# Criss-cross attention: four of the next image's blocks move into the stretch that makes the attention weights

## Chip, cores and metric

One Trainium2 chip, one of its cores. The metric is the device time of one execution in microseconds; the median of a few executions is what counts.

## The reference

For each of 8 images of 512 channels and 96 x 96 pixels: three 1x1 convolutions give q and k (64 channels each) and v (512). Each pixel attends to the pixels of its own row and of its own column, in one softmax over both (a pixel does not see itself in its column). The output is gamma times the weighted sum of v, plus x.

```
q, k, v = conv1x1(x, wq) + bq, conv1x1(x, wk) + bk, conv1x1(x, wv) + bv
e_row = einsum('ncyx,ncyi->niyx', q, k)
e_col = where(diag, -1e30, einsum('ncyx,ncix->niyx', q, k))
a_row, a_col = split(softmax(concat([e_row, e_col], 1), 1))
out = gamma * (einsum('niyx,ncyi->ncyx', a_row, v) + einsum('niyx,ncix->ncyx', a_col, v)) + x
```

## The kernel before

**Numbers.** Values go through TensorE (PE) in f16 as a high and a low half; a product is three matmuls (high-high, high-low, low-high) into one sum. Transposes and energies are f32.

**Blocks.** An image is cut into 24 blocks of four rows (`NB`, `L`; 384 pixels). For a block of image `m`, `project` does the following. ACT issues the load of x two blocks ahead (`load_x`). DVE finds the block's largest value (`block_amax`), PE turns it (`turn_amax`), DVE makes powers of two (`block_powers`), PE spreads them over the partitions (`spread_scale`), DVE keeps them (`block_scale`), and ACT and DVE make the two halves of x (`split_hi`, `split_lo`). PE then projects q and k (`project_qk`, 12 matmuls), ACT keeps them (`keep_qk`); PE projects v in three parts (`project_v`, 12 matmuls each), ACT and DVE take the halves of v out of PSUM (`value_hi`, `value_lo`) and SP stores them in DRAM (`store_v`). PE makes the energies of the four rows (`row_energies`), DVE their maxima (`row_max`), ACT their exponentials (`row_exps`), SP stores these (`store_row_exp`).

**Weights.** When an image is projected, `weights(k, more)` makes its attention weights. First 24 column energies: POOL gathers q and k by column (line 391), DVE copies k (`column_k`, line 677), PE multiplies, DVE takes maxima, ACT exponentials. Then a chain of small instructions joins column and row statistics into two factors. Then 24 column units: POOL multiplies by the factor (line 397), PE makes four transposes (line 903), ACT writes the high half (line 533), DVE the low half (line 752). Then 24 row units: SP loads the stored exponentials into one of two buffers, POOL multiplies (line 408), PE transposes (line 919), ACT and DVE write the halves (lines 539, 764). PSUM has a ring of four banks for these units. The first block of the next image is scaled and split among the units.

**Steps.** The averages of image `k` are 192 steps: for each of four chunks of 128 channels (`g`) 24 column steps and 24 row steps. A step is 12 matmuls of 96 columns on one slot of values (line 856); SP loads the values, four slots (`VR`) ahead of their use. A column step is taken out of PSUM by ACT (even) or DVE (odd); a row step by DVE, which adds it; POOL adds x (loaded by SP, `load_res`) and SP stores the output. The first column steps of a chunk overwrite the place of the previous chunk's output, so ACT and DVE wait until that has been stored (`chunk_stored`). PSUM has three banks for steps.

**Order.** Each engine runs its own list of instructions in order. The loop runs over `m` from 1 to 7: `weights(m - 1)`, then 24 slots (`slots`), each of which holds one block of image `m` and some steps of image `m - 1`. A chunk's column half is two slots of 12 steps, its row half four slots of 6. Within a slot `quarters` deals the steps to four places: after q and k, and after each part of v. Image 0 is projected without steps ahead of the loop, and the steps of image 7 stand alone behind it. SP's list holds the loads of values and of x, the stores of v, row exponentials and outputs, each behind its wait.

Of the kernel before, what the change touches and what calls it, by code (L numbers as in the profile page):

```python
# [16 lines left out]
S = 96  # L17
# [16 lines left out]
COL_SLOTS = 2  # L34
ROW_SLOTS = 4
STEPS = 2 * NB
# [4 lines left out]
def slots():  # L41

    b = 0
    for g in range(CH):
        for row, n in ((False, COL_SLOTS), (True, ROW_SLOTS)):
            for u in range(n):
                yield b, g, row, list(range(u * NB // n, (u + 1) * NB // n))
                b += 1


def quarters(steps):

    n = len(steps)
    cuts = [(q * n + 3) // 4 for q in range(5)]
    return [steps[cuts[q]:cuts[q + 1]] for q in range(4)]

# [7 lines left out]
def criss_cross(nc, x, wqkT, bqk, wvT, bv, gamma, out):  # L64
    ctx = ExitStack()
    with ctx:
# [67 lines left out]
        row_weight = [res[0:S, i, :] for i in range(2)]  # L134
# [22 lines left out]
        e_ps = [bank[i][0:S, 0:BL] for i in (3, 5, 6, 7)]  # L157

# [54 lines left out]
        s_rin = [sem(f"row_exp_loaded{i}") for i in range(2)]  # L213
# [41 lines left out]
        def _(sp):  # L255
# [58 lines left out]

            def project(m, b, parts):

                if b > 0:
                    store_row_exp(m, b - 1)
                for q, part in enumerate(parts):
                    for s in part:  # L320
                        step(*s)
                    if q > 0:
                        store_v(m, b, q - 1)
# [3 lines left out]
            def weights(k):  # L327
# [18 lines left out]
                for i in range(2, NB):  # L346
                    load_row_exp(i)
# [3 lines left out]
            with sp.Fori(1, N) as m:  # L351
                weights(m - 1)
                for b, g, row, js in slots():
                    project(m, b, quarters([(m - 1, g, row, j) for j in js]))
            weights(N - 1)
# [7 lines left out]
        def _(pool):  # L363
# [18 lines left out]
            def weights(k):  # L382
# [17 lines left out]
                for i in range(2):  # L400
                    pool.wait_ge(s_ost[i], k * (16 * CH * NB // RR) + 16 * SEED)
                    alone(pool)
                for i in range(NB):
                    pool.wait_ge(s_rin[i % 2], k * (8 * NB) + (i // 2 + 1) * 16)
                    alone(pool)
                    if i >= 2:
                        pool.wait_ge(s_rwT, k * NB + (i - 1))
                    pool.tensor_tensor(row_weight[i % 2].rearrange("p (l n) -> p l n", l=L),  # L408
                                       row_st[:, i % 2, :].rearrange("p (l n) -> p l n", l=L),
# [23 lines left out]
        def _(act):  # L433
# [32 lines left out]
            def row_exps(m, b):  # L466
                act.wait_ge(s_nmr, m * NB + (b + 1))
                ge(act, s_rst[b % 2], m * (8 * NB) + (b // 2) * 16)
                if b < 2:
                    ge(act, s_rw, m * NB)  # L470
# [20 lines left out]

            def project(m, b, parts):
                if b + XR < NB:
                    load_x(m, b + XR)
                if b > 0:
                    row_exps(m, b - 1)
                keep_qk(m, b)
                for q, part in enumerate(parts):
                    if q > 0:
                        value_hi(m, b, q - 1)  # L500
                    for s in part:
                        step(*s)
                    if q == 1 and b + 1 < NB:
                        split_hi(m, b + 1)
# [3 lines left out]
            def weights(k, more):  # L508
# [3 lines left out]
                for i in range(NB):  # L512
# [10 lines left out]
                    else:  # L523
                        act.wait_ge(s_csub, k * (NB // 2) + (i // 2 + 1))
                        part = col_exp[:, i * BL:(i + 1) * BL]
                        act.activation(part, part, ACT.Exp).then_inc(s_cexp, 1)
# [4 lines left out]
                for i in range(NB):  # L531
                    act.wait_ge(s_cwT, k * NB + (i + 1))
                    act.activation(colw_hi[:, i * L:(i + 1) * L, :], e_ps[i % 4].rearrange("p (l n) -> p l n", l=L),
# [427 lines left out]
```

## Time and profile before

| | |
|---|---|
| median of 3 runs | 4491.33 us |
| lowest, highest | 4490.31, 4500.2 us |
| the profiled execution | 4499.01 us |
| its span, first to last instruction | 4497.2 us |
| mean granted clock of TensorE, as a share of 2.4 GHz | 0.857 |
| busy PE, DVE, ACT, POOL | 87%, 57%, 42%, 30% of the span |
| moved | 971.36 MB, 216 GB/s over the span |

The time is that of the device; the span is what the profile shows of the same execution, 1.8 us less. Busy shares are means over stages of different kinds. A stretch is given in microseconds from the start of the span. PEclk is the granted clock as a share of 2.4 GHz; it has two levels, 1.00 and 0.50 (1.2 GHz). A "<-" behind an idle time names what ended it. "DMA share" is the mean busy share of the core's 16 DMA engines and can pass 1 where transfers overlap.

### The profile page before, as it was taken

What the parts mean: (1) busy time and instruction counts of PE and PEld (TensorE: products, weight loads), DVE (VectorE), ACT (ScalarE), POOL (GpSimd) and SP (SyncE); (2) the same over time, 40 slices, a digit from 0 to 9 for tenths busy, and PEclk for the clock granted to TensorE, in tenths of its full rate; (3) what the DMA queues carried; (4) which work ended last, traced back from release to release, by engine and by line L of the source; (5) the groups of instructions that cost most, each with busy time, mean ns of one, the idle gap of its engine ahead of it and who ended that gap; (6) DMA issues with size and microseconds to landing.
All of it is one profiled execution on the core that took longest, in us unless ns stands there. A gap on an engine that the chain in (4) does not pass through costs nothing.

```text
span 4497.2 us, 103217 instructions
## 1 busy us (share of the span) xinstructions
PE 3921.9 (87%) x33838; PEld 2558.1 (57%) x33838; DVE 2569.5 (57%) x4190; ACT 1888.6 (42%) x4339; POOL 1335.9 (30%) x1358
## 2 busy tenths in 40 slices
PE   7997999979998799987999789987999979998766
PEld 3555555655555555565555555555555555556565
DVE  4555665655656566565665656556556555666433
ACT  3544444444443444444444444444444444443321
POOL 0004222332224322242222422225222342224424
PEclk9995999869997799968999589995999869997555
DMA  4541888628985488945999279881888728895589
GB/s 122 145 132 49 271 272 277 209 87 270 281 272 176 121 274 271 289 124 176 285 283 279 72 233 286 268 263 42 274 269 278 221 79 276 269 278 169 155 257 285
DMA packets 1064986, 971.36 MB, mean 216 GB/s; under 512 B 68048, under 2 KB 990160, under 8 KB 1064400
## 3 DMA queue, kind: packets, MB, share of 16 engines
q1 hardware_dynamic: 963024, 813.17, 59.1%
q10 hardware_dynamic: 101376, 151.01, 11.0%
q8 instruction: 291, 4.77, 0.4%
q14 instruction: 295, 2.42, 0.2%
HBM read 633.61 MB, written 330.30 MB: 214 GB/s over the span
## 4 chain that ended last, share of the span: by engine, by line
PE 44%; DMA 22%; DVE 10%; POOL 7%; issue 6%; SPq 6%; ACT 3%; POOLq 0%; DVEq 0%; ACTq 0%
PE bank L822 20%; PE bank L856 11%; DMA res<-in_x 9%; PE bank L885 7%; DMA v_slot<-v_dram 6%; DVE x_amax L601 5%; DMA row_st<-row_exp_dram 4%; POOL kept L397 3%; DMA out<-kept 3%; PE bank L881 2%; POOL res L408 2%; POOL kept L419 2%; ACT row_st L473 2%; PE bank L833 2%; SPq L295 2%
## 5 line engine op out<-in xcount | busy, mean ns | idle before, releaser
L419 POOL TENSOR_TENSOR kept<-res,kept 128x384 f32<-128x384 f32 x768 | 857.1, 1120 | 2364.9 <-DMA res<-in_x 2180.5
L626 DVE SCALAR_TENSOR_TENSOR v_st<-bank,v_st 128x512 f16<-128x512 f32 x576 | 398.0, 691 | 1079.6 <-ACT v_st L480 1074.5
L822 PE MATMUL bank<-wv_hi,xh 128*128 128x512 f16 x2304 | 886.2, 385 | 0.0
L822 PE MATMUL bank<-wv_lo,xh 128*128 128x512 f16 x2304 | 882.6, 383 | 0.0
L822 PE MATMUL bank<-wv_hi,xl 128*128 128x512 f16 x2304 | 881.2, 382 | 0.0
L480 ACT ACTIVATE v_st<-bank 128x512 f16<-128x512 f32 x576 | 345.1, 599 | 819.5 <-PE bank L822 818.9
L856 PE MATMUL bank<-roww_hi,v_slot 96*128 96x96 f16 x6144 | 531.1, 215 | 76.5 <-DMA v_slot<-v_dram 63.7
L856 PE MATMUL bank<-colw_hi,v_slot 96*128 96x96 f16 x6144 | 490.3, 216 | 112.2 <-ACT kept L489 62.4
L489 ACT ACTIVATE kept<-bank,gbv,u_col 128x384 f32<-128x384 f32 x384 | 373.7, 1004 | 420.7 <-DMA out<-kept 220.1
L643 DVE SCALAR_TENSOR_TENSOR kept<-bank,u_row,kept 128x384 f32<-128x384 f32 x768 | 452.2, 612 | 134.8 <-PE bank L856 115.1
L856 PEld LDWEIGHTS bank<-colw_hi,v_slot 96*128 96x128 f16 x6144 | 442.7, 104 | 141.6 <-ACT kept L489 69.4
L856 PEld LDWEIGHTS bank<-roww_hi,v_slot 96*128 96x128 f16 x6144 | 447.2, 102 | 132.3 <-issue 60.2
L649 DVE TENSOR_SCALAR kept<-bank,u_col,gbv 128x384 f32<-128x384 f32 x384 | 355.6, 932 | 263.2 <-DMA out<-kept 147.1
L473 ACT ACTIVATE row_st<-bank,stats 96x96 f32<-96x96 f32 x768 | 248.9, 330 | 599.6 <-DVE stats L633 599.6
L856 PE MATMUL bank<-roww_lo,v_slot 96*128 96x96 f16 x3072 | 475.4, 215 | 0.0
L856 PE MATMUL bank<-colw_lo,v_slot 96*128 96x96 f16 x3072 | 461.1, 216 | 0.0
L822 PEld LDWEIGHTS bank<-wv_hi,xl 128*128 128x128 f16 x2304 | 226.6, 98 | 280.7 <-issue 13.0
L619 DVE SCALAR_TENSOR_TENSOR xl<-x_ring,sc_tab,xh 128x1536 f16<-128x1536 f32 x192 | 379.2, 1975 | 1.6 <-ACT xh L453 1.6
L453 ACT ACTIVATE xh<-x_ring,sc_tab 128x1536 f16<-128x1536 f32 x192 | 300.1, 1563 | 118.3 <-DVE sc_tab L615 118.3
L822 PEld LDWEIGHTS bank<-wv_hi,xh 128*128 128x128 f16 x2304 | 227.5, 99 | 214.5 <-issue 11.4
L822 PEld LDWEIGHTS bank<-wv_lo,xh 128*128 128x128 f16 x2304 | 228.4, 99 | 212.8 <-issue 9.3
L601 DVE TENSOR_REDUCE x_amax<-x_ring 128x1 f32<-128x1536 f32 x192 | 333.6, 1738 | 5.0 <-DMA x_ring<-in_x 5.0
(115 smaller groups left out, 5779.6 us busy)
## 6 DMA issues: line engine op xcount, KB each, us to landing
v_slot<-v_dram SPq DMA_DIRECT2D x1536, 192.0 KB, 4.3
x_ring<-in_x ACTq DMA_DIRECT2D x192, 768.0 KB, 7.3
v_dram<-v_st SPq DMA_DIRECT2D x576, 256.0 KB, 5.1
res<-in_x SPq DMA_DIRECT2D x768, 192.0 KB, 5.0
out<-kept SPq DMA_DIRECT2D x768, 192.0 KB, 4.9
row_exp_dram<-row_st SPq DMA_DIRECT2D x192, 144.0 KB, 4.7
row_st<-row_exp_dram SPq DMA_DIRECT2D x192, 144.0 KB, 2.2
x_ring<-in_wvT SPq DMA_DIRECT2D x1, 1024.0 KB, 5.6
```

Of the source, the lines that this page charges most:

```text
L419: pool.tensor_tensor(kept[:, j * BL:(j + 1) * BL], res[:, j % RR, :], kept[:, j * BL:(j + 1) * BL], ALU.add).then_inc(s_out, 1)
L473: last = act.activation(row_st[:, b % 2, r * S:(r + 1) * S], er_ps[:, r * S:(r + 1) * S], ACT.Exp, bias=row_nmax[:, at:at + 1], accum_out= ...
L480: act.activation(v_st[:, j, :, 0, :], v_ps[(b * GR + j) % 2].rearrange("p (g c) -> p g c", g=CH), ACT.Copy, scale=1.0 / P_SCALE).then_inc( ...
L489: act.activation(kept_by_col[:, j * L:(j + 1) * L, :], b_ps[j % 3].rearrange("p (l n) -> p l n", l=L), ACT.Identity, scale=u_col[:, 0:1], ...
L601: dve.tensor_reduce(x_amax[:, b % 2:b % 2 + 1], x_ring[:, b % XR, :], AX.X, ALU.max, apply_absolute_value=True).then_inc(s_amax, 1)
L619: dve.scalar_tensor_tensor(out=xl[:, b % 2, :, :].rearrange("p c n -> p (c n)"), in0=x_ring[:, b % XR, :], scalar=sc_tab[:, b, 0:1], in1=x ...
L626: dve.scalar_tensor_tensor(out=v_st[:, j, :, 1, :], in0=v_ps[(b * GR + j) % 2].rearrange("p (g c) -> p g c", g=CH), scalar=1.0 / P_SCALE, ...
L643: dve.scalar_tensor_tensor(out=kept[:, at], in0=b_ps[j % 3], scalar=u_row[:, j:j + 1], in1=kept[:, at], op0=ALU.mult, op1=ALU.add).then_in ...
L649: dve.tensor_scalar(kept_by_col[:, j * L:(j + 1) * L, :], b_ps[j % 3].rearrange("p (l n) -> p l n", l=L), u_col[:, 0:1], gbv[:, g:g + 1], ...
L822: last = pe.matmul(v_ps[(b * GR + j) % 2], v[:, b % 2, c, j * P:(j + 1) * P], w[:, c, :], start=c == 0 and i == 0, stop=c == CH - 1 and i ...
L856: last = pe.matmul(b_ps[j % 3][:, r * S:(r + 1) * S], v[:, r, half, :], a[:, j * L + r, :], start=i == 0, stop=i == 2)
L885: last = pe.matmul(e_ps[i % 4][:, line], qk_col[i % 2][0:CQ, line], k_col[i % 2][:, line], start=False, stop=r == L - 1)
```

## The change

In every turn of the loop, blocks 0 to 3 of image `m` are now projected within `weights(m - 1)`, and 20 slots follow instead of 24. Block 0 is scaled and split during the column energies. A `part` is a quarter of a block's work (q and k, or one part of v with what goes along). `weight_units` lists the 48 units, with one part after every third, on all engines; 16 parts make four blocks.

A chunk's column half is one slot of 24 steps (`COL_SLOTS` 1), in three runs of eight, one behind each part of v. A row half is as before.

The units use three PSUM banks (5 to 7) instead of four, since bank 3 is needed for row energies. Row exponentials are loaded straight into three buffers (`RW`), in which POOL multiplies in place; a load waits for the transposes of the unit three before (`s_rwT`). The small instructions that scale v (`u_row` to `g_row`) move from the statistics chain to the head of `weights` on DVE. In each block DVE's `block_amax` of the block two ahead now stands before the third `value_lo`, and not at the block's end.

```diff
-COL_SLOTS = 2
+EARLY = 4
+COL_SLOTS = 1
+RW = 3
 def slots():
-    b = 0
+    b = EARLY
 def quarters(steps):
-    cuts = [(q * n + 3) // 4 for q in range(5)]
+    cuts = [(q * n + 3) // 4 for q in range(5)] if steps[0][2] else [0, 0, n // 3, 2 * n // 3, n]
+def weight_units(more):
+    for u in range(2 * NB):
+        yield ("row" if u >= NB else "col"), u % NB
+        if more and u % 3 == 2:
+            yield "part", (u // 3 // 4, u // 3 % 4)
...
+        t_ps = [bank[5 + i][0:S, 0:BL] for i in range(3)]
 # SP
+            def part(m, b, q, steps):
+                if q == 0 and b > 0:
+                    store_row_exp(m, b - 1)
+                for s in steps:
+                    step(*s)
+                if q > 0:
+                    store_v(m, b, q - 1)
                 def load_row_exp(i):
-                    if i >= 2:
-                        sp.wait_ge(s_rw, k * NB + (i - 1))
-                    sp.dma_start(row_st[:, i % 2, :], row_exp_dram[k, :, i, :]).then_inc(s_rin[i % 2], 16)
+                    if i >= RW:
+                        sp.wait_ge(s_rwT, k * NB + (i - RW + 1))
+                    sp.dma_start(row_weight[i % RW], row_exp_dram[k, :, i, :]).then_inc(s_rin[i % RW], 16)
+                sp.wait_ge(s_out, k * (CH * NB) + SEED)
...
-                for i in range(2, NB):
-                    load_row_exp(i)
+                sp.wait_ge(s_gT, k + 1)
+                load_row_exp(2)
+                for kind, at in weight_units(more):
+                    if kind == "part":
+                        part(k + 1, *at, [])
+                    elif kind == "row" and at + RW < NB:
+                        load_row_exp(at + RW)
 # ACT
+            def part(m, b, q, steps):
+                if q == 0:
+                    if b + XR < NB:
+                        load_x(m, b + XR)
+                    if b > 0:
+                        row_exps(m, b - 1)
+                    keep_qk(m, b)
+                else:
+                    value_hi(m, b, q - 1)
+                for s in steps:
+                    step(*s)
+                if q == 1 and b + 1 < NB:
+                    split_hi(m, b + 1)
...
+                    if more and i == 15:
+                        split_hi(k + 1, 0)
 # DVE
+            def part(m, b, q, steps):
+                if q == 0:
+                    if b > 0:
+                        row_max(m, b - 1)
+                    if b + 1 < NB:
+                        block_powers(m, b + 1)
+                else:
+                    if q == 3 and b + 2 < NB:
+                        block_amax(m, b + 2)
+                    value_lo(m, b, q - 1)
+                if q == 1 and b + 1 < NB:
+                    block_scale(m, b + 1)
+                for s in steps:
+                    step(*s)
+                if q == 2 and b + 1 < NB:
+                    split_lo(m, b + 1)
...
+                    if more and i == 8:
+                        block_amax(k + 1, 0)
+                    if more and i == 12:
+                        block_powers(k + 1, 0)
+                    if more and i == 14:
+                        block_scale(k + 1, 0)
+                    if more and i == 18:
+                        split_lo(k + 1, 0)
+                    if more and i == 20:
+                        block_amax(k + 1, 1)
 # PE
+            def part(m, b, q, steps):
+                if q == 0:
+                    project_qk(m, b)
+                    if b + 1 < NB:
+                        turn_amax(m, b + 1)
+                else:
+                    project_v(m, b, q - 1)
+                if q == 1 and b + 1 < NB:
+                    spread_scale(m, b + 1)
+                if q == 3:
+                    row_energies(m, b)
+                for s in steps:
+                    step(*s)
...
+                pe.wait_ge(s_colf, k + 1)
+                pe.wait_ge(s_g, k + 1)
+                for kind, at in weight_units(more):
+                    if kind == "col":
+                        if at >= 3:
+                            pe.wait_ge(s_cwlo, k * NB + (at - 2))
+                        pe.wait_ge(s_cw, k * NB + (at + 1))
...
+                    else:
+                        part(k + 1, *at, [])
```

## Rows read from the trace of the kernel before

**Rows 1.** The page: PE's granted clock in 40 equal slices of the span.

```profile
PEclk9995999869997799968999589995999869997555
```

**Rows 2.** By stretch: length, busy PE, PEld, DVE, ACT, POOL; clock, DMA share, GB/s.

```profile
34.00:325.00 291.00, 284.12 (x1506) 144.73 (x1506) 150.34 (x237) 142.07 (x335) 1.63 (x2) 1.00 0.48 137
862.50:912.60 50.10, 48.23 (x216) 36.14 (x216) 33.91 (x69) 22.40 (x107) 19.93 (x24) 0.50 0.14 42
921.70:940.70 19.00, 17.84 (x104) 14.71 (x105) 16.20 (x29) 13.12 (x23) 19.00 (x25) 0.59 0.00 0
940.70:980.20 39.50, 19.94 (x98) 13.34 (x98) 14.73 (x26) 13.02 (x25) 19.96 (x23) 0.50 0.29 83
980.20:1023.10 42.90, 39.62 (x417) 26.03 (x415) 21.24 (x31) 21.50 (x33) 0.00 (x0) 0.91 0.58 168
1085.20:1128.20 43.00, 37.89 (x416) 25.24 (x414) 22.84 (x32) 22.04 (x40) 1.90 (x2) 0.96 0.69 217
1190.40:1230.40 40.00, 36.25 (x416) 24.36 (x414) 22.84 (x32) 22.09 (x40) 1.89 (x2) 1.00 0.74 230
1230.40:1293.30 62.90, 60.11 (x543) 36.43 (x541) 40.37 (x64) 24.50 (x57) 25.26 (x23) 1.00 1.04 325
1293.30:1338.80 45.50, 39.42 (x416) 26.16 (x415) 22.99 (x32) 22.08 (x40) 1.92 (x2) 0.92 0.65 197
4281.60:4310.50 28.90, 20.71 (x292) 19.02 (x293) 10.78 (x13) 11.69 (x12) 2.98 (x3) 0.68 0.70 217
```

**Rows 3.** What PE waited for, 980.4 to 1402 us: total, times, longest.

```profile
PE bank L801 <- DVE x_amax L601: 11.7, 22, 0.7
PE bank L856 <- ACT kept L489: 9.2, 3, 4.3
```

**Rows 4.** DMA issues in the row weights, 940.7 to 980.2: median us to landing.

```profile
row_st<-row_exp_dram SPq DMA_DIRECT2D x22, 144.0 KB, 2.2
```

**Rows 5.** DMA issues in a column half, 1190.4 to 1230.4: median us to landing.

```profile
v_slot<-v_dram SPq DMA_DIRECT2D x24, 192.0 KB, 3.2
```

**Rows 6.** By stretch, another image's four column halves: their sum.

```profile
sum 167.10, PE 151.42 PEld 100.18 DVE 89.56 ACT 87.70 POOL 5.44; mean PE 37.85 PEld 25.05 DVE 22.39 ACT 21.93 POOL 1.36
```

**Rows 7.** What PE waited for in image 0's projection, 34 to 325 us.

```profile
PE bank L801 <- DVE x_amax L601: 3.7, 22, 0.2
```

**Rows 8.** Groups by line and shape, whole span: busy us, mean ns; idle before.

```profile
L752 DVE SCALAR_TENSOR_TENSOR colw_lo<-bank,g_col,colw_hi 96x384 f16<-96x384 f32 x192 | 115.0, 611 | 28.3 <-ACT colw_hi L533 26.6
L453 ACT ACTIVATE xh<-x_ring,sc_tab 128x1536 f16<-128x1536 f32 x192 | 300.1, 1563 | 118.3 <-DVE sc_tab L615 118.3
L619 DVE SCALAR_TENSOR_TENSOR xl<-x_ring,sc_tab,xh 128x1536 f16<-128x1536 f32 x192 | 379.2, 1975 | 1.6 <-ACT xh L453 1.6
L601 DVE TENSOR_REDUCE x_amax<-x_ring 128x1 f32<-128x1536 f32 x192 | 333.6, 1738 | 5.0 <-DMA x_ring<-in_x 5.0
```

**Rows 9.** DVE in order of time within the column energies: start, us.

```profile
884.54 0.55 DVE L690 TENSOR_REDUCE stats<-bank 96x4 f32<-96x384 f32 x1 [0.49 <-PE bank L885]
```

**Rows 10.** PE in order of time within the column weights: scale products, next transposes.

```profile
928.86 0.58 PE L805 MATMUL bank<-tiny,const_row 1*128 1x1 f32 x2
...
930.23 1.03 PE L903 MATMUL bank<-ident,kept 96*96 96x96 f32 x5
```

**Rows 11.** By stretch: transposes at either clock; the first projection after the weights.

```profile
930.30:936.40 6.10, 6.10 (x39) 6.07 (x40) 5.96 (x10) 4.76 (x9) 6.10 (x8) 0.50 0.01 1
936.40:939.80 3.40, 2.32 (x19) 1.44 (x17) 3.08 (x6) 2.78 (x6) 3.40 (x6) 1.00 0.00 0
980.20:984.20 4.00, 4.00 (x15) 1.93 (x13) 0.87 (x2) 0.49 (x1) 0.00 (x0) 0.50 0.60 146
984.20:990.00 5.80, 5.80 (x76) 4.17 (x74) 2.19 (x7) 3.74 (x5) 0.00 (x0) 1.00 0.44 140
```

**Rows 12.** ACT in order of time: row exponentials begin, then q and k kept.

```profile
1146.86 0.34 ACT L473 ACTIVATE row_st<-bank,stats 96x96 f32<-96x96 f32 x1 [3.92 <-DVE stats L633]
...
1148.14 0.67 ACT L460 ACTIVATE qk_all<-bank,bqk_sb,sc_tab 128x384 f32<-128x384 f32 x1
```

More of the change, by code:

```diff
@@ L313, in step, with weights @@
                     load_res(k, g, j - (NB - 2))
-            def project(m, b, parts):
[L317 to L323, printed above, removed]
+            def part(m, b, q, steps):
[5 more added lines that the diff above has]
+                    store_v(m, b, q - 1)
+            def project(m, b, parts):
+                for q, steps in enumerate(parts):
+                    part(m, b, q, steps)
                 if b == NB - 1:
                     store_row_exp(m, b)
-            def weights(k):
+            def weights(k, more):
                 for i in range(2):
@@ L490, in step @@
                                ACT.Identity, scale=u_col[:, 0:1], bias=gbv[:, g:g + 1]).then_inc(s_cevA, 1)
-            def project(m, b, parts):
[L493 to L504, printed above, removed]
+            def part(m, b, q, steps):
[11 more added lines that the diff above has]
+                    split_hi(m, b + 1)
+            def project(m, b, parts):
+                for q, steps in enumerate(parts):
+                    part(m, b, q, steps)
                 if b == NB - 1:
@@ L651, in step @@
                                       ALU.mult, ALU.add).then_inc(s_cevD, 1)
-            def project(m, b, parts):
-                if b > 0:
-                    row_max(m, b - 1)
-                if b + 1 < NB:
-                    block_powers(m, b + 1)
-                for q, part in enumerate(parts):
-                    if q > 0:
-                        value_lo(m, b, q - 1)
-                    if q == 1 and b + 1 < NB:
-                        block_scale(m, b + 1)
-                    for s in part:
-                        step(*s)
-                    if q == 2 and b + 1 < NB:
-                        split_lo(m, b + 1)
-                if b + 2 < NB:
-                    block_amax(m, b + 2)
+            def part(m, b, q, steps):
[14 more added lines that the diff above has]
+                    split_lo(m, b + 1)
+            def project(m, b, parts):
+                for q, steps in enumerate(parts):
+                    part(m, b, q, steps)
                 if b == NB - 1:
@@ L887, in weights @@
                     last.then_inc(s_ec, 1)
+                    if more and i == 11:
+                        turn_amax(k + 1, 0)
+                    if more and i == 13:
+                        spread_scale(k + 1, 0)
                 pe.wait_ge(s_cexp, k * NB + NB)
@@ new lines, in weights @@
+                pe.wait_ge(s_g, k + 1)
+                for kind, at in weight_units(more):
+                    if kind == "col":
+                        if at >= 3:
+                            pe.wait_ge(s_cwlo, k * NB + (at - 2))
+                        pe.wait_ge(s_cw, k * NB + (at + 1))
+                        for r in range(L):
+                            y = at * L + r
+                            last = pe.transpose(t_ps[at % 3][:, r * S:(r + 1) * S], col_exp[:, y * S:(y + 1) * S],
+                                                ident[0:S, 0:S])
+                        last.then_inc(s_cwT, 1)
+                    elif kind == "row":
+                        if at >= 3:
+                            pe.wait_ge(s_rwlo, k * NB + (at - 2))
+                        else:
+                            pe.wait_ge(s_cwlo, k * NB + (NB - 2 + at))
+                        pe.wait_ge(s_rw, k * NB + (at + 1))
+                        for r in range(L):
+                            line = slice(r * S, (r + 1) * S)
+                            last = pe.transpose(t_ps[at % 3][:, line], row_weight[at % RW][:, line], ident[0:S, 0:S])
+                        last.then_inc(s_rwT, 1)
+                    else:
+                        part(k + 1, *at, [])
```

153 lines of the change are left out of this document (53 added, 100 removed).

## Prediction

> **What bounds the kernel now.** I read the clock line of the page first [rows 1]: PE's clock falls in every image at the same place. The page by stretch then gives one image's parts [rows 2]. An image costs 540 us, of which 419 are the eight halves in which the previous image's steps run beside this image's blocks. There PE is the bound: a row half (62.9 us, PE busy 60.1, clock 1.00) is four blocks and 24 steps. A block alone costs 291.0/24 = 12.1 us of PE at clock 1.00 (the stretch that projects image 0), so a step is (62.9 - 48.5)/24 = 0.6 us. In a row half the DMA is full as well (share 1.04, 325 GB/s). A column half, two blocks and 24 steps, should be 24.2 + 14.4 = 38.6 us; it takes 40.0 to 45.5, because PE waits for the last chunk's outputs to land before column averages may be overwritten (9.2 us in three halves) [rows 2, 3]. The other 121 us are column energies (50.1), the statistics chain, column weights (19.0, POOL busy throughout) and row weights (39.5, PE, DVE, ACT and POOL all idle half of it: two buffers, a 2.2 us load each round) [rows 2, 4]. All of that runs at clock 0.50 to 0.59. So the change moves four blocks from a full stretch into an idle one. The question is what they cost there.
>
> **The column halves.** Each loses one block. The remaining one has PE work 12.1 + 14.4 = 26.5 us, but the steps now come in runs of eight on a ring of four value slots, where the old runs were of three. A slot's load lands 3.2 us after issue [rows 5]; with SP's issue and the signals, an estimate, 3.5. The fifth step of a run needs the slot that the first gave back; three steps of 0.6 pass meanwhile, so it stands still for 1.7 us. Three runs, the first partly behind the wait below: 4 us. The start is set by the outputs' landing, not by PE: at present the fourth step waits until some 10.5 us after the row half's end (three steps, about 5.6 of the block's 12.1 us, a wait of 3.1 us). That does not move. After it come 21 steps (12.6), two value products and the row energies (about 6.2) and the stalls (4), thus 10.5 + 22.8 = 33.3; I take 33.5. The first half of an image has nothing to drain: 26.5 + 4 = 30.5. Together 131.0 against 171.4 in the image shown and 167.1 in another [rows 2, 6], mean 169.2: **-38 us an image**. Bounds: 29.3 a half without load stalls; from above 28.9 (a tail half without any block, same ring, clock 0.68 [rows 2]) plus a whole uncovered block, 41.
>
> **The row halves** keep their blocks. In `part`, DVE's block maximum moves ahead of `value_lo`, so PE's `turn_amax` stops waiting for it: 11.7 us an image [rows 3]. But with the DMA at 1.04 I count only a quarter: **-3 us** (bounds 0 and -10). In image 0, where DMA is at 0.48, the whole 3.7 us [rows 7] goes, once.
>
> **Energies.** DVE gets two maxima (1.74 each), one `split_lo` (1.98) and two tiny groups [rows 8]. It is idle 0.49 us before each reduction [rows 9] and PE follows right behind it (48.2 of 50.1 busy [rows 2]), so each big insertion costs its length less 0.49: 1.25 + 1.25 + 1.49 = 4.0. PE gets one turn and one scale product, 930.23 - 928.86 = 1.4 plus 0.4 [rows 10]. ACT's `split_hi` is covered (22.4 of 50.1 busy). The five scale instructions that leave the statistics chain save about 0.5; in front of `column_k(0)`, behind DVE's new wait for the outputs, they stand beside POOL's first copy and cost nothing unless POOL is done first. Sum **+5 us** (bounds +2, +7).
>
> **The weights stretch**, now 58.5 us, gets four blocks. Twelve units (transposes, `hi`, `lo`) stand beside each.
> PE: 12.1 + 12 x 0.49 = 18 us a block at full clock, at most 2 x 12.1 + 12 x 0.63 = 32 at half (a unit is four transposes: 2.32/19 x 4 at clock 1.00, 6.10/39 x 4 at 0.50 [rows 11]).
> DVE and ACT: each engine has less work than that (DVE 12 x 0.61 + 150/24 = 13.6; ACT 13.1/2 + 142/24 = 12.5 [rows 2, 8]), but the hand-written order chains them. The maximum and `value_lo` precede the next three `lo`; these precede `row_max`, which ACT's row exponentials await (1.28), then `keep_qk` (1.4) [rows 12], and only then the next `hi`; `split_hi` (1.56) awaits `block_scale`, `split_lo` awaits `split_hi`. Round the loop DVE's 13.6 and ACT's 1.28 + 1.4 + 1.56 + two `hi` of 0.55 add to **19.0 us a block**, more than PE at full clock.
> In the two row blocks SP adds to it: `load_row_exp` is queued behind `store_v` and `store_row_exp`, which wait for `value_lo` and the exponentials. After each block's last `value_lo` the next units' rows need a store issue, a load (2.2 [rows 4]) and POOL's multiply (0.85) each, before PE, ACT and DVE go on: 22 us a block.
> First block 18 (nothing behind it, but the clock starts low), second 19, then 22 and 22, run-out 3: 84. Bounds: 78 if clock and loads never bind, 4 x 32 = 128 if the clock stays at half.
> The clock decides the rest. In the energies it stood at 0.50 though PE was busy 48 of 50 us; it rose after 4 us of dense projection, at 984 us [rows 11], and fell in column halves in which PE stood waiting (0.92, 0.96) [rows 1, 2]. In the new stretch PE stands idle 2 to 4 us a few times a block, so I expect falls, and rises in the long value products; nearest is a column half, not the energies. I add 5: 89, **+30.5 us**.
> The Trainium skill ("TensorE: Matmul & The Clock Gate", Part 4: PE-mode transpose) says that transposes do not engage the full clock. The trace differs: after 6.1 us of nothing but transposes the clock was 1.00 for 3.4 us [rows 11]. By the skill the stretch would lean to the low clock, and the sum to rival A's 4627.
>
> Beside these, at no cost: the three-bank ring (a bank is out for 0.6 + 0.55 + 0.61 and hops, 2.2 us, below three units of POOL's 0.83; uncovered 0.1 us a unit), PE's waits for the two factors (POOL's first multiply comes later anyway) and SP's wait for the outputs ahead of the first row loads (those are needed 70 us later).
>
> **Sum.** -38 - 3 + 5 + 30.5 = -5.5 us for each of seven images: -38. Once: -3.7 in image 0 and about -4 in the last row weights (three row buffers instead of two, no blocks). Together -46 on the profiled execution's 4499.0: 4453. That execution is 7.7 us above the median 4491.3; on the median it is **4445 us**. The number is a small difference of large terms: 41 us go out of the halves, 35 come back.
>
> **Rivals.**
> A, slower: the clock stays at half through most of the weights stretch, as it does in the energies before it, so PE (32 us a block at most) is the bound, not the loop. For: clock 0.50 and 0.59 there now. Against: at half clock PE never waits, it is dense, and so it was when the clock rose at 984 us. Price: a stretch of 115 rather than 89 gives +26 x 7 = +182: 4627. It turns the sign from a stretch of 89 + 5.5 + 1.1 = 96 us on.
> B, slower: the column halves are bound by loads (40 us, near the upper bound). For: the ring of four, and DMA already at 0.65 to 0.74 there. Against: a row and a column half moved 325 x 62.9 and 230 x 40.0, 29.6 MB; less a block's 1.7 (an x load of 768 KB, three value stores of 256 KB, one of 144 KB) that is 28, at 325 GB/s 86 of the 96 us. Price: 6.5 x 3 + 4 = 24 an image: 4610; the sign turns at 35.2 us a half.
> C, faster: falls of the clock are hidden by the loop (PE has 1 us to spare a block) and the loads come in time: stretch 80, halves 31.5. -9 - 7 = -16 an image more: 4333.
> D: nothing moves, since PE's work is the same and only its place changes: within 9 us of 4491. For: the terms nearly cancel.
>
> **How the numbers follow.** Forecast 0.46, A 0.19, B 0.12, C 0.16, D 0.07. What this kernel's measurement can tell from no change is about 0.2%, 9 us. The forecast's own spread (10 us an image, 70 in all) puts 0.36 of its 0.46 at faster, 0.02 at the same and 0.08 at slower. C is faster, A slower, D the same; of B, 0.04 lies below its turning point. Faster 0.36 + 0.16 + 0.04 = 0.56, the same 0.02 + 0.07 = 0.09, slower 0.08 + 0.19 + 0.08 = 0.35. The likeliest case's own range is 4375 to 4515. The range reaches just past C's time below and to B's above, which leaves out half of A, half of B and under half of C: 4325 to 4605.
>
> **What would show it.** Right: column halves near 33 us with short waits of PE for `v_slot` in each run of eight; the weights stretch near 89 us with DVE and ACT waiting for each other and PE's idle time before transposes released by `lo`; clock between 0.6 and 0.9 there; energies near 55 us; row halves near 62. Wrong: a weights stretch over 96 us (A, if its clock is near 0.5; the SP queue, if PE's waits before row transposes end at POOL and its row loads), or column halves over 36 (B).

## The result and the profile after

The changed kernel takes 4625.17 us (median, 4609.34 to 4635.52), the kernel before beside it 4490.82: a ratio of 1.0287, 95% interval 1.0265 to 1.0309. The change costs 134 us. The forecast was 4445 us, with a range from 4325 to 4605: the time lies above the range, and the kernel got slower where it was forecast to get faster.

The page of the changed kernel: span, busy PE, PE's clock.

```profile
span 4622.3 us, 103020 instructions
...
PE 4009.7 (87%) x33838; PEld 2618.6 (57%) x33838; DVE 2602.9 (56%) x4190; ACT 1893.7 (41%) x4339; POOL 1364.8 (30%) x1358
...
PEclk9987999789996899968999689986899879987555
```

The clock line's troughs are shallower (its lowest digit between the first image and the tail is 6, where before had 5 [rows 1]), and yet the mean clock fell from 0.857 to 0.849. The stages of one image show where it fell. The first line holds the column energies and the statistics, the second the column weights, the third the row weights (both now with two blocks), then come the first column half, a row half, a column half, a row half and a column half; columns as in [rows 2].

```profile
869.60:931.20 61.60, 51.13 (x228) 38.13 (x228) 43.90 (x91) 24.75 (x111) 20.52 (x24) 0.50 0.14 45
931.20:972.40 41.20, 37.87 (x222) 22.54 (x222) 27.15 (x42) 22.57 (x44) 20.29 (x26) 0.88 0.26 74
972.40:1031.00 58.60, 41.60 (x225) 23.33 (x223) 27.45 (x46) 22.56 (x52) 19.98 (x21) 0.83 0.39 113
1031.00:1066.10 35.10, 29.99 (x353) 21.49 (x353) 17.08 (x23) 17.66 (x26) 0.00 (x0) 0.87 0.60 173
1066.10:1127.20 61.10, 59.83 (x541) 36.91 (x540) 38.93 (x63) 23.99 (x57) 25.94 (x23) 0.99 1.05 330
1127.20:1162.00 34.80, 29.28 (x355) 21.98 (x353) 18.13 (x24) 17.44 (x26) 1.92 (x2) 0.87 0.70 217
1162.00:1224.00 62.00, 59.82 (x541) 36.91 (x540) 39.27 (x63) 23.94 (x56) 25.53 (x22) 0.99 1.04 325
1224.00:1261.30 37.30, 31.59 (x354) 22.03 (x352) 18.38 (x24) 17.27 (x26) 1.99 (x3) 0.83 0.66 201
```

Taken from the first to the last instruction of each stage in the two traces, as means over the seven images (us an image):

| stage | before | after | measured | forecast |
|---|---|---|---|---|
| energies and statistics | 57.3 | 61.6 | +4.3 | +5 |
| weights stretch | 58.8 | 100.5 | +41.7 | +30.5 |
| four column halves | 168.7 | 145.2 | -23.5 | -38 |
| four row halves | 249.0 | 245.9 | -3.1 | -3 |
| image 0's projection, once | 324.9 | 318.3 | -6.6 | -3.7 |
| last row weights, once | 36.7 | 31.1 | -5.6 | -4 |

The first four rows sum to +19.4 an image where -5.5 was forecast. Seven times 19.4, less 12.2 once, is +124; the two spans differ by 125.1. So the miss lies in two terms: 11 us an image in the weights stretch and 14.5 in the column halves, together 7 x 25.7 = 180.

Two sets of waits belong to them. In the row weights, 972.4 to 1031 us, by PE, by POOL and by SP's queue (what it waited for: total us, times, longest):

```profile
PE bank L957 <- POOL res L427: 17.0, 8, 5.5
...
POOL res L427 <- DMA res<-row_exp_dram: 53.6, 10, 28.8
...
SPq L283 <- DVE v_st L652: 23.3, 6, 5.9
SPq L352 <- PE bank L957: 10.3, 9, 3.6
```

PE waits for POOL's multiply, and POOL for the row load. The load itself is not slow; the issues of the same window, with their median time to landing:

```profile
res<-row_exp_dram SPq DMA_DIRECT2D x21, 144.0 KB, 2.5
```

It lands 2.5 us after its issue (2.2 before [rows 4]). SP has not issued it yet, since SP stands at line 283, the wait of `store_v` for DVE's `value_lo`.

In the four column and four row halves that follow, 1026 to 1402 us, PE's waits:

```profile
PE bank L888 <- DMA v_slot<-v_dram: 15.9, 26, 1.4
PE bank L888 <- ACT kept L506: 7.9, 4, 2.4
```

The two lines hold the stops (idle time of PE) for value slots and those in which PE waits for ACT, which in its turn waits until the last chunk's outputs are stored. The same two lines in the first column half alone, where no outputs stand in the way:

```profile
PE bank L888 <- DMA v_slot<-v_dram: 3.7, 5, 1.1
PE bank L888 <- ACT kept L506: 1.0, 1, 1.0
```

Of the 15.9 us for value slots 12.1 lie in the column halves (3.7, 2.8, 3.3, 2.3), the rest in the row halves. These are 3.0 us of stops for value slots in a column half and, in the three later ones, 2.3 for outputs, less than forecast (4 and 3.1). The halves are longer all the same, and in them PE runs at 1.2 GHz behind such stops; e8 below tests whether that is the reason. One value product of the first column half, behind a stop of 1.03 us (PE in order of time: start, us):

```profile
1050.64 0.24 PE L888 MATMUL bank<-colw_hi,v_slot 96*128 96x96 f16 x1 [1.03 <-ACT kept L506]
...
1053.48 0.63 PE L856 MATMUL bank<-wv_hi,xh 128*128 128x512 f16 x1
...
1057.26 0.38 PE L856 MATMUL bank<-wv_hi,xh 128*128 128x512 f16 x1
```

The same matmul takes 0.63 us and, four microseconds later, 0.38.

### The profile page after: what moved, and what is told of

It reads as the page before. It is cut to its first block, busy times and chain, and to the rows that moved or that the text cites. A ratio compares the mean times of both kernels' runs of the same rounds, so it can differ in the third digit from the quotient of the medians.

```text
span 4622.3 us, 103020 instructions
## 1 busy us (share of the span) xinstructions
PE 4009.7 (87%) x33838; PEld 2618.6 (57%) x33838; DVE 2602.9 (56%) x4190; ACT 1893.7 (41%) x4339; POOL 1364.8 (30%) x1358
## 3 DMA queue, kind: packets, MB, share of 16 engines
q10 hardware_dynamic: 101376, 151.01, 10.5%
## 4 chain that ended last, share of the span: by engine, by line
PE 46%; DMA 23%; DVE 10%; issue 8%; SPq 7%; POOL 4%; ACT 3%; POOLq 0%; DVEq 0%; ACTq 0%
PE bank L856 19%; PE bank L888 10%; DMA res<-in_x 9%; DMA v_slot<-v_dram 8%; PE bank L921 5%; PE bank L848 5%; DMA res<-row_exp_dram 3%; DMA out<-kept 2%; SPq L296 2%; POOL kept L438 2%; DVE xl L645 2%; PE bank L865 2%; SPq L309 2%; PE bank L917 2%; DVE v_st L652 1%
## 5 line engine op out<-in xcount | busy, mean ns | idle before, releaser
L438 POOL TENSOR_TENSOR kept<-res,kept 128x384 f32<-128x384 f32 x768 | 867.2, 1134 | 2204.4 <-DMA res<-in_x 1791.9
L856 PE MATMUL bank<-wv_hi,xh 128*128 128x512 f16 x2304 | 922.1, 400 | 0.0
L856 PE MATMUL bank<-wv_lo,xh 128*128 128x512 f16 x2304 | 915.4, 397 | 0.0
L856 PE MATMUL bank<-wv_hi,xl 128*128 128x512 f16 x2304 | 909.0, 395 | 0.0
L888 PE MATMUL bank<-colw_hi,v_slot 96*128 96x96 f16 x6144 | 570.1, 229 | 189.0 <-DMA v_slot<-v_dram 103.5
L888 PEld LDWEIGHTS bank<-colw_hi,v_slot 96*128 96x128 f16 x6144 | 495.5, 111 | 241.2 <-ACT kept L506 82.9
L888 PE MATMUL bank<-colw_lo,v_slot 96*128 96x96 f16 x3072 | 529.6, 229 | 0.0
L645 DVE SCALAR_TENSOR_TENSOR xl<-x_ring,sc_tab,xh 128x1536 f16<-128x1536 f32 x192 | 427.4, 2226 | 1.9 <-ACT xh L472 1.6
L888 PEld LDWEIGHTS bank<-colw_lo,v_slot 96*128 96x128 f16 x3072 | 340.8, 111 | 3.3
```

The source lines that it names most:

```text
L438: pool.tensor_tensor(kept[:, j * BL:(j + 1) * BL], res[:, j % RR, :], kept[:, j * BL:(j + 1) * BL], ALU.add).then_inc(s_out, 1)
L645: dve.scalar_tensor_tensor(out=xl[:, b % 2, :, :].rearrange("p c n -> p (c n)"), in0=x_ring[:, b % XR, :], scalar=sc_tab[:, b, 0:1], in1=x ...
L856: last = pe.matmul(v_ps[(b * GR + j) % 2], v[:, b % 2, c, j * P:(j + 1) * P], w[:, c, :], start=c == 0 and i == 0, stop=c == CH - 1 and i ...
L888: last = pe.matmul(b_ps[j % 3][:, r * S:(r + 1) * S], v[:, r, half, :], a[:, j * L + r, :], start=i == 0, stop=i == 2)
```

## The experiments

Where the text says "sharing", the low half of the row weights has no place of its own and is written over the high half, which makes room.

**The order of SP's list.** The stores of a part stand behind the next three units' row loads:

```diff
+                held = []
                 for kind, at in weight_units(more):
                     if kind == "part":
-                        part(k + 1, *at, [])
+                        held.append(at)
                     elif kind == "row" and at + RW < NB:
                         load_row_exp(at + RW)
+                    if held and (kind, at) != ("part", held[-1]) and at % 3 == 2:
+                        part(k + 1, *held.pop(0), [])
+                for at in held:
+                    part(k + 1, *at, [])
```

> The changed kernel, but on SP's list in the weights stretch each part's store (of values or row exponentials) stands behind the loads for the next three units instead of ahead of them. Theory Q (row loads queue behind stores that wait for value_lo): PE's waits for POOL before row transposes fall from 17.0 us to under 6, the row part of the stretch from 58.6 to about 50 us, the time from 4625 to about 4565. Rival K (the low clock and the loop between DVE and ACT set the row part): it stays within 3 us of 58.6, the time within 20 us of 4625.

Measured: 4545.72 us, ratio 1.0086 (1.0057 to 1.0115). The weights stretch is 89.8 us on the mean. The same two stages and the same waits in another image of this kernel, 1518.4 to 1567.3 us; the stages first:

```profile
1477.20:1518.40 41.20, 37.02 (x222) 22.82 (x222) 28.32 (x42) 22.76 (x44) 20.24 (x26) 0.87 0.26 75
1518.40:1567.30 48.90, 38.78 (x224) 21.83 (x222) 26.03 (x45) 22.44 (x52) 17.16 (x21) 0.86 0.46 135
```

and the waits of PE and of SP's queue in the second of them:

```profile
PE bank L962 <- POOL res L432: 8.0, 11, 2.3
...
SPq L352 <- PE bank L962: 27.2, 13, 5.2
SPq L283 <- DVE v_st L657: 2.3, 1, 2.3
```

SP now waits in the loads' own line for PE to free a buffer, and 2.3 instead of 23.3 us for values. PE's waits for POOL fell from 17.0 to 8.0 us (under 6 was expected). Only the row part moved (58.6 to 48.9); the column part, which loads nothing, has its 41.2. The queue cost 10.7 us an image, about the whole shortfall of this term.

**The value ring.** `VR = 6`, with sharing to make room, in the new and in the old order:

> The changed kernel with six value slots instead of four; to make room the low half of the row weights is written over the high half, so the row averages are wrong and nothing else moves. Theory L (a ring of four cannot feed runs of eight): PE's waits for value slots in the loop fall from 15.9 us an image to under 4, column halves from 36.2 to about 33, the time to about 4540. Rival C (the low clock in column halves is what makes them long, and stops come from the landing of the outputs): waits fall but halves stay within 1 us, time over 4595.

> The kernel before with six value slots instead of four (the low half of the row weights over the high half, so the row averages are wrong; no other work changes). Theory L (the ring is short for runs of eight, which only the changed kernel has): the kernel before, with runs of three, gains under 40 us: over 4450. Rival G (the ring is short in any case, and the changed kernel's gain of 205 us from it has nothing to do with its runs): 4490 - 150 or more, under 4340.

Measured: 4419.86 (0.9798, 0.9772 to 0.9824) and 4441.97 (0.9877, 0.984 to 0.9913). The ring is worth far more in the new order, and more than the stops that it removes. Theory L had the direction of both and the size of neither: 4540 was expected for the first, and a gain under 40 us for the second (55 measured). What the sharing gives by itself is priced by four more:

> The changed kernel with six value slots and the room for them made as in e11_residual_ring_of_four, nothing left out: e3_ring_of_six without its shared place for the low half. Its difference from the changed kernel (4625) is what the ring of four costs there. Theory A (sharing the place gave 57 us of e3_ring_of_six's 205): 4470 to 4490, so the ring is worth some 145. Theory L (sharing gives nothing; the new layout of e11 costs 57): the same 4470 to 4490 here, but then e15 stands at 4680 and e16 at 4625.

> The kernel before with one edit: the low half of the row weights is written over the high half, as in all kernels here with six slots and no other room (its row averages are therefore not the reference's), with the ring of four as it is. It prices the sharing in the old order, and so e5_before_ring_of_six. Theory A: 4435 to 4450, as e5_before_ring_of_six, whose 49 us then are the sharing's and not the ring's. Theory L: 4480 to 4500, and the ring's share in e5 stands.

> The changed kernel with the layout of e11_residual_ring_of_four alone (one diagonal mask read four times, rows of constants in the 97th partition, small columns in one tile, one buffer of row exps), the value ring of four and the order of the stores as in the changed kernel; nothing left out. Theory A: as the changed kernel, 4610 to 4640. Theory L (the layout costs 57): 4670 to 4690.

> The changed kernel with one edit: the low half of the row weights is written over the high half (its row averages are therefore not the reference's), ring of four as it is. Theory A: 4560 to 4580, 57 us below the changed kernel. Theory L: 4610 to 4640.

Measured: e13 4465.84 (0.9931, 0.991 to 0.9952); e14 4496.51 (0.9997, 0.9979 to 1.0015); e15 4640.8 (1.0317, 1.0275 to 1.0359); e16 4610.38 (1.0249, 1.021 to 1.0288). Sharing gives nothing in the old order; in the new one the sharing and the new layout differ from the changed kernel by 15 us each way, with intervals that overlap its own. So neither theory's 57 us exists as such, and the ring's price is 4625 - 4466 = 159 us with nothing left out (175 against e15, 190 for e3 against e16), and about 55 in the old order (e14 against e5). Two column halves of e13 with the row half between them, and the second one cut at 1117 us, within PE's stop for the outputs, and at 1120.2, where that stop ends:

```profile
1020.30:1046.80 26.50, 25.65 (x354) 18.84 (x354) 16.92 (x23) 17.42 (x26) 0.00 (x0) 1.00 0.75 215
1046.80:1105.60 58.80, 58.77 (x540) 36.47 (x538) 36.14 (x62) 24.21 (x57) 19.88 (x20) 1.00 1.09 321
1105.60:1140.60 35.00, 27.32 (x353) 20.75 (x354) 19.90 (x25) 17.20 (x26) 3.98 (x4) 0.90 0.82 250
1105.60:1117.00 11.40, 7.21 (x67) 4.65 (x67) 5.27 (x10) 3.21 (x11) 3.98 (x4) 1.00 1.01 326
1117.00:1120.20 3.20, 0.07 (x2) 0.07 (x3) 0.92 (x1) 1.12 (x2) 0.00 (x0) 0.61 0.75 212
1120.20:1140.60 20.40, 20.03 (x286) 16.02 (x287) 13.71 (x14) 12.87 (x14) 0.00 (x0) 0.89 0.72 213
```

PE's waits in e13, 1016 to 1390 us:

```profile
PE bank L880 <- ACT kept L498: 19.4, 3, 6.5
...
PE bank L880 <- DMA v_slot<-v_dram: 1.2, 4, 0.4
```

The first column half, 26.5 us, is the sum of one block and 24 steps (12.1 + 14.4 = 26.5) at clock 1.00: with 4.7 us of stops gone (3.7 and 1.0 above) it is 8.6 us shorter than in the changed kernel. The other halves keep 35: PE's wait for the last chunk's outputs took 6.9 us in three halves of the changed kernel and now takes 19.4, and it ends later, on the mean 14.4 us after the half begins and not 9.7. Why the outputs land later there was not followed up. The clock of the half shown is 1.00 up to 1117 us, falls within that stop (6.5 us long) and is 0.89 behind it. The row halves lose 2.6 us each, too: PE is busy in all of the 58.8 us.

**Work in place of the stops.** The changed kernel, with sixteen matmuls that compute nothing used behind the fourth step of each run:

```diff
                 for s in steps:
                     step(*s)
+                    if not s[2] and s[3] % 8 == 3:
+                        for _i in range(16):
+                            pe.matmul(bank[0][0:S, 384:512], ident_bf[:, :],
+                                      neg_diag[:, :, :].rearrange("p l n -> p (l n)")[:, 0:P], start=True, stop=True)
```

> The changed kernel with 16 filler matmuls of 128 columns (into spare PSUM columns that nobody reads) behind the fourth step of every run of eight in the column halves, where PE waits for value slots. Theory C (the stops cost more than they last, since the clock falls behind them: 12.0 of a half's 36.7 us are at 0.50): with PE busy in the stops the time at half clock falls under 7 us a half and the halves do not get longer, 36 us or less: 4625 or below. Rival W (only the stops themselves count): the fillers are added work, 0.9 to 1.8 us three times a half, halves of 39 to 41 us: 4690 to 4740.

Measured: 4562.74 us, ratio 1.0153 (1.0113 to 1.0193), 62 us less by work added. Two of its column halves:

```profile
1129.90:1164.70 34.80, 30.37 (x401) 23.48 (x399) 18.11 (x24) 17.48 (x26) 1.89 (x2) 0.93 0.71 219
1226.20:1261.10 34.90, 30.83 (x401) 24.14 (x399) 18.16 (x24) 16.88 (x26) 1.96 (x3) 0.90 0.70 217
```

Where the changed kernel's same halves stood at 0.87 and 0.83, these stand at 0.93 and 0.90. By the clock's records, on the mean over the seven images, a column half spent 11.3 us at 1.2 GHz in the changed kernel (4.3 before) and 5.4 here, a row half 1.9 and 0.4. Four times 5.9 and 1.5 are 30 us an image less at half clock, 15 if half of it is lost time. The halves fell by 9.3 us an image (column halves 145.2 to 139.5, row halves 245.9 to 242.3), the time of the added work included. The Trainium skill ("TensorE: Matmul & The Clock Gate", HAM oscillation, in Part 1) prices time at the low clock so, at half its length; here the trace gives back less than that, about two thirds.

**Two other places for the block's parts.** The cuts of a column block at 3, 10 and 17 steps, so that three steps precede the first value product; and the block taken out of the row halves, not the column halves:

```diff
-    cuts = [(q * n + 3) // 4 for q in range(5)] if steps[0][2] else [0, 0, n // 3, 2 * n // 3, n]
+    cuts = [(q * n + 3) // 4 for q in range(5)] if steps[0][2] else [0, 3, 10, 17, n]
...
-COL_SLOTS = 1
-ROW_SLOTS = 4
+COL_SLOTS = 2
+ROW_SLOTS = 3
```

> The changed kernel with a column half's steps dealt 3, 7, 7, 7 instead of 0, 8, 8, 8, so that three steps run before the first part of v. Theory L (PE waits for value loads in long runs): the first slots are reloaded during that part of v, the first run loses its stop, about 1 us a half, 4 x 7 x 1 = 28: about 4597. Rival D (the landing of the last chunk's outputs sets the start, and nothing before it counts): within 10 us of 4625.

> The changed kernel, but the four early blocks are taken from the row halves (three blocks and 24 steps) and the column halves keep two blocks with 12 steps each. Theory M (a row half is bound by the DMA as much as by PE): three blocks leave it at 57 to 60 us instead of 61.5, column halves go back to some 43: about 4625 + 7 x (25 - 12) = 4716. Rival P (PE alone bounds it): a row half falls by a block, to 50 us, and the time to about 4625 + 7 x (25 - 46) = 4480.

Measured, the first: 4647.06 (1.0302, 1.0282 to 1.0322), column halves 149.4 us an image: PE's waits for value slots fell from 185.6 to 167.3 us, those for outputs rose from 66.0 to 94.8. Neither theory holds (4597, or within 10 us of 4625): runs of seven did not help, as the wait for the outputs took more than the slots gave. The second: 4604.36 (1.0235, 1.0196 to 1.0273): a row half fell by 6 us, to 55.5, not by the 12.1 of a block, while the column halves went back to the 42 of before. The time came out between the two theories. A block's place in a row half is worth half its PE time, since PE's stops for value slots in a row half rose from 1.4 to 5.1 us.

**The maximum.** In the kernel before, `block_amax` alone moved ahead of the third `value_lo`:

> The kernel before with one part of the change alone: DVE's block maximum stands ahead of the third value_lo. No block moves. If PE's wait for it (11.7 us an image, 3.7 in image 0) goes where the DMA leaves room: row halves -3 us an image, column halves -0.5 us a block, image 0 -3.7: about 4450 to 4465. If the DMA takes all of it: within 9 us of 4491.

Measured: 4511.9 against 4510.78, 1.0004 (0.9985 to 1.0023). PE's waits over the whole span, the kernel before first:

```profile
PE bank L856 <- DMA v_slot<-v_dram: 109.7, 161, 2.6
PE bank L801 <- DVE x_amax L601: 94.9, 177, 12.7
PE bank L856 <- ACT kept L489: 62.4, 24, 4.3
```

```profile
PE bank L856 <- DMA v_slot<-v_dram: 159.5, 205, 2.2
...
PE bank L856 <- ACT kept L489: 72.9, 24, 4.8
...
PE bank L801 <- DVE x_amax L601: 13.2, 1, 13.2
```

Of 82 us less for the maximum, 60 come back as waits for value slots and outputs. The row halves became 3.3 us an image shorter, as counted, and the column halves 2.8 longer. Image 0's projection ended 6.8 us earlier, at 318.1 and not 324.9 us.

**Both cures.** Stores later and a ring of six, first with sharing, then with room made for it in other ways:

> The changed kernel with both repairs: stores behind the row loads on SP's list, and six value slots (row averages wrong as in the other kernels with six). If the two causes are separate (one in the row part of the weights stretch, one in the halves), their gains add: 4625 - 80 - 205 = 4340. If both only pass the time to one common bound (the DMA, the loop of DVE and ACT), 4400 or more.

> The changed kernel with both cures at once and nothing left out: the stores of the parts stand behind the next row loads in SP's list (as in e1_stores_later), and the value ring has six slots (as in e6_later_and_ring), here with the low half of the row weights kept in its own place. The room comes from three others: the residual ring has three slots and not four, the row exps one buffer and not two, and the rows of constants lie in the 65th partition of the low keys. The first load into the sixth value slot waits until the last row weight is multiplied, since the softmax factors lie there. If these three cost nothing (theory L and Q together, as e6_later_and_ring showed them): 4340 us, between 4325 and 4360, a ratio of 0.964 to the kernel before, weights stretch 88 us, column halves 129 us an image. Rival S, the smaller buffers take back part: SP's queue then waits one step longer for a residual slot and ScalarE for the store of the row exps, 1 to 3 us in each of 28 row halves and of 24 blocks: 4370 to 4420.

> The same kernel as e9_both_complete with 64 matmuls more, which compute nothing that is used, behind the third step of each column half but the first of an image, where the trace of e6_later_and_ring shows TensorE stopped for up to 6.3 us on the evictions that wait for the stores of the output chunk before. Theory C (the price of a stop is its length and the clock behind it; there 8.9 us of a column half ran at clock 0.50): faster than e9_both_complete by 20 to 50 us, the time at half clock in these halves falling below 6 us. Rival S (a stop costs its length alone): the same within 10 us, or slower where the fillers outlast the stop.

> As e9_both_complete (six value slots, the parts' stores behind the next row loads, nothing left out), but the residual ring keeps its four slots and the softmax factors their place in it. The room comes from the rows of constants, which move to the unused 97th partition of the column weights, the diagonal mask, of which one copy stands and is read four times, the small columns in one tile, and one buffer of row exps as in e9_both_complete. In e9_both_complete's trace SP waited 141.6 us for GpSimd before residual loads, which e6_later_and_ring did not show, and ScalarE then 112.7 us for value stores that were queued behind. If that is the whole price (theory L and Q): as e6_later_and_ring, 4340 us, between 4325 and 4365, ratio 0.966 to the kernel before. Rival S, the price lies in the one buffer of row exps: as e9_both_complete, 4400 to 4420.

> e6_later_and_ring with one edit: one buffer of row exps and not two, so that ScalarE waits for the store of one block's exps before it writes the next block's. As in e6_later_and_ring the low half of the row weights overwrites the high half, so the row averages are not the reference's. It separates what e11_residual_ring_of_four costs above e6_later_and_ring (57 us). Theory B, the one buffer is the price: 4385 to 4405. Theory A, the price is that of a low half with a place of its own, which the kernels with six slots and a shared place had been spared: 4330 to 4350; then e3_ring_of_six and e5_before_ring_of_six, which share the place too, showed up to 57 us too much of the ring's gain.

Measured: e6 4336.82 (0.9643, 0.9606 to 0.968): the two gains add. e9 4415.29 (0.9815, 0.9784 to 0.9845): rival S. e11 4393.9 (0.9757, 0.973 to 0.9784), between the two theories: with the residual ring's fourth slot back, SP's wait before residual loads fell from 141.6 to 1.6 us, and 21 of e9's 78 us returned (the place of the constants differs too). e12 4337.43 (0.9632, 0.9609 to 0.9655): the one buffer of exps costs nothing. e16 and e15 put some 15 us each on sharing and on the layout; the rest of the 57 us between e11 and e12 stays open. With nothing left out, e11 is the fastest kernel here, 2.4% below the kernel before.

e11's row weights, 49.0 us where the changed kernel's took 58.6:

```profile
2535.60:2584.60 49.00, 38.41 (x224) 21.99 (x224) 26.17 (x45) 22.42 (x52) 17.05 (x21) 0.86 0.47 135
```

e10, 64 matmuls in the stop that remains (behind one more wait, for q and k to be kept): 4412.04 (0.9815, 0.9785 to 0.9845), no gain on e9, though the time at half clock in these halves fell from 9.6 to 4.9 us. One half of e9 and the one of e10 that answers to it, each cut where PE's stop for the outputs ends:

```profile
1183.70:1198.70 15.00, 8.89 (x67) 5.23 (x67) 6.53 (x11) 4.26 (x13) 3.98 (x4) 0.79 1.02 332
1198.70:1218.80 20.10, 19.77 (x285) 15.86 (x286) 13.74 (x14) 12.75 (x14) 0.00 (x0) 0.90 0.69 200
```

```profile
1175.30:1190.20 14.90, 10.86 (x133) 8.26 (x133) 6.14 (x11) 4.29 (x13) 3.98 (x4) 0.95 0.96 310
1190.20:1211.20 21.00, 20.65 (x285) 16.39 (x286) 13.73 (x14) 12.76 (x14) 0.00 (x0) 0.88 0.71 210
```

The clock rose ahead of that point, 0.79 to 0.95, and not behind it, 0.90 and 0.88. On the mean over these halves PE's stop ends 14.0 us after the half begins in e9 and 14.4 in e10; 3.1 of its 6.3 us are left in e10, so the added work does not outlast it. The time at half clock ahead of its end fell from 4.0 to 0.5 us, where a faster PE only waits longer; behind it 5.6 and 4.4 us stayed, and from there to the half's end it takes 21.2 and 20.9 us. So theory C failed here: the half-clock time that went lay where the outputs' landing, and not PE's work, set the end.

## Why the prediction was wrong

- **What bounds the kernel, and what moves.** Right. Four blocks left the halves and went into the weights, and every term has the forecast's sign. It was called a small difference of large terms, and it was one: two errors of 11 and 14.5 us on terms of 30.5 and 38, both to the slow side, turned -5.5 into +19.4.
- **Column halves, 131.0 forecast, 145.2 measured.** The step that failed is "After it come 21 steps (12.6), two value products and the row energies (about 6.2) and the stalls (4)": it runs all of that at full clock. The start was nearly right: in the three later halves the outputs let PE go on 9.7 us after the half begins (10.5 forecast). From there to the end it took 27.0 us where the sum has 22.8. The stops in that stretch were no larger than counted, 3.1 us. What lacked is the clock behind them: 11.4 of the 27.0 us ran at 1.2 GHz, and half of that is 5.7 (12.6 + 6.2 + 3.1 + 5.7 = 27.6). The first half shows it bare: 30.5 forecast, 35.1 measured at clock 0.87, where 26% of 35.1 us are at half clock, 4.6 lost. That low clock was the cause, and not only a companion, is shown in part: matmuls that compute nothing, put into the stops, raised it and made the halves shorter (e8). The 132.7 us of e13, with a ring of six, are near the forecast by luck: its first half is 26.9 and not 30.5, the others 35.3 and not 33.5, since the outputs land later. The rows were there: I used the falls to 0.92 and 0.96 of column halves that waited [rows 2] for the weights stretch and not for the halves themselves.
- **Weights stretch, 89 forecast, 100.5 measured.** The step that failed is "22 us a block" for the row blocks. That SP's queue delays the row loads was seen, but priced as one store issue, one load and one multiply at the end of a block. The queue holds up loads at each of the three values and at the row exponentials: POOL waited 53.6 us of 58.6, and a row block took 29. With the queue put right (e1) the stretch is 89.8 us. The loop of DVE and ACT was sized right: 41.2 us for the two column blocks, 18 + 19 and most of the 5 for the clock.
- **Rival A** gave 4627, and the time came out there, but not by A: the clock in the stretch was 0.88 and 0.83, not 0.50. The Trainium skill's rule on transposes ("TensorE: Matmul & The Clock Gate", Part 4: PE-mode transpose), which leaned to A, is not borne out by these rows. A's turning point, a stretch of 96 us, was a sound alarm, for the other cause that the text named beside it (PE's waits end at POOL and its row loads).
- **Rival B**, halves bound by loads at 40 us: wrong in size (36.3), yet its turning point of 35.2 us a half was passed. Its ground, the ring of four, was right, since six slots take the stops away (e13); its end, halves as long as the loads, was not, since the DMA share in the three shown was 0.60 to 0.70.
- **Energies, row halves, one-off terms**: energies and row halves came within 1 us an image, the last row weights gave 5.6 us for 4. Image 0 gained 6.6 us where 3.7 was counted. The earlier maximum alone accounts for it, as e4 gained 6.8 there; the 3.7 us of stops went, and PE was busy 3 us less as well (284.1 and 281.1), for which no run shows the reason. The row halves' -3 is right, but e4 shows that alone it is worth nothing.
- **Range and chances.** The forecast's own spread, 10 us an image, was too narrow: the sum missed by 24.9 an image. Both failed terms had the same kind of cause, a queue or a clock that turns a short wait into a longer one, and both add.

## What to carry to other kernels

A stop of PE in a dense stretch is to be counted with the clock behind it: here 4.7 us of stops in a half cost 8.6, and a longer ring that removed them was worth three times more in the new order than in the old. When work is moved between two loads in a hand-written queue, its stores move too, and each store waits for an engine; put the loads that feed the stage ahead of them. Where the sum is a small difference of large terms, ask for each term which neighbour, idle until now, must not come late.

## What the runs showed of the hardware

- PE's clock fell to 1.2 GHz in the four column halves of an image whose longest single stop was 2.4 us, the stops for value slots 0.6 us on the mean (12.1 us in 20); with 16 small matmuls behind the fourth step of each run it fell less (0.83 to 0.90 in one half).
- The clock went up and down within a stretch of transposes mixed with projections (0.88, 0.83), where transposes and waits before stood at 0.50 to 0.59 on the mean [rows 2].
- Work added to PE made one kernel 62 us faster (e8); in another it raised the clock as well, 0.79 to 0.95 ahead of the outputs' landing, and did nothing for the time (e10).
